# A bidirectional state-space stage whose step multiplications are spread over two engines, in a long single-core pipeline

## The diff under test

In four of the 32 steps of a turn (5, 13, 21, 29) the row of B comes from DRAM by a broadcast DMA into the step's decay buffer, GpSimd multiplies it by `dx` there, and ScalarE writes the decay into `B_ps` instead; TensorE's copy and VectorE's multiplication of these steps fall away, and the scan reads the two operands with their places swapped. The rows stored to DRAM per direction are 64 instead of 32. TensorE adds a product to `y_ps` three steps late instead of two, and the gate moves by one step. In the graph attention, the order of the two score tiles of a slot is turned over where the maxima before it were of the first head. In the edge stage the 64 indirect writes come first, wait for the first two VectorE results only, and the indirect read comes behind them.

```diff
--- before.py
+++ after.py
@@ -64,13 +64,23 @@
     ALU, ACT = mybir.AluOpType, mybir.ActivationFunctionType
     TURNS = LAYERS * PAIRS
     STEPS = 2 * NST
+    ASIDE = (5, 13, 21, 29)
     DEEP = 4
-    PE_SHIFT, SHIFT = 3, 4
+    PE_SHIFT, SHIFT, LATE = 3, 4, 3
 
     pe_s = Steps("xc var fold xp cf cb dt0 BC0 rest0 low0 dt1 BC1 rest1 D0 low1 D1")
     act_s = Steps("xc sq lnv rstd fold A_exp D A_neg xn xp cf_abs cf_relu cf_exp cf_ln cb_abs cb_relu cb_exp cb_ln "
                   "dt_abs0 dt_relu0 dt_exp0 dt_ln0 C_copy0 B_hi0 B_mid0 B_parts0 "
                   "dt_abs1 dt_relu1 dt_exp1 dt_ln1 C_copy1 B_hi1 z B_mid1 B_parts1")
+    def inside(step):
+
+        turn, k = step
+        return turn * (STEPS - len(ASIDE)) + k - sum(m < k for m in ASIDE)
+
+    def aside(turn, k):
+
+        return turn * len(ASIDE) + sum(m < k for m in ASIDE)
+
     pool_s = Steps("xhat u0 u1 delta0 dx0 delta1 dx1")
 
     with ExitStack() as ctx:
@@ -97,7 +107,7 @@
         u, delta, dx = some("u", [P, L]), some("delta", [P, L]), some("dx", [P, L])
         Bpart = [sb(f"Bpart_{d}", [96, L], bf16) for d in range(2)]
         digit = sb("digit", [96, L], bf16)
-        Crow = some("Crow", [2 * NST, L])
+        BCrow = some("BCrow", [4 * NST, L])
         dA, hst, hC, Cb = (some(n, [P, L], DEEP) for n in ("dA", "h", "hC", "Cb"))
 
         pp = ctx.enter_context(nc.psum_tensor("pp", [P, L], fp32))
@@ -111,6 +121,7 @@
         c_stored = [sem(f"c_stored{i}") for i in range(2)]
         c_here = [sem(f"c_here{i}") for i in range(DEEP)]
         gated, updated, sel_set = sem("gated"), sem("updated"), sem("sel_set")
+        aside_here, aside_decay, aside_dbu = sem("aside_here"), sem("aside_decay"), sem("aside_dbu")
 
         halves = [slice(0, HALF), slice(HALF, L)]
 
@@ -143,7 +154,7 @@
                 def store_rows(d, t):
 
                     sp.wait_ge(act_done, act_s.after(f"C_copy{d}", t))
-                    sp.dma_start(c_rows[d, :, :], Crow[d][:, :]).then_inc(c_stored[d], 16)
+                    sp.dma_start(c_rows[d, :, :], BCrow[d][:, :]).then_inc(c_stored[d], 16)
 
                 def fetch(k, t):
 
@@ -151,8 +162,15 @@
                     if n == 0:
                         sp.wait_ge(c_stored[d], t * 16 + 16)
                     for i in range(2):
+                        row = c_rows[d, (2 + i) * NST + n:(2 + i) * NST + n + 1, :].broadcast_to([C, L])
+                        sp.dma_start(Cb[k % DEEP][i * C:(i + 1) * C, :], row).then_inc(c_here[k % DEEP], 16)
+
+                def fetch_aside(k):
+
+                    d, n = dir_of(k)
+                    for i in range(2):
                         row = c_rows[d, i * NST + n:i * NST + n + 1, :].broadcast_to([C, L])
-                        sp.dma_start(Cb[k % DEEP][i * C:(i + 1) * C, :], row).then_inc(c_here[k % DEEP], 16)
+                        sp.dma_start(dA[k % DEEP][i * C:(i + 1) * C, :], row).then_inc(aside_here, 16)
 
                 def turn(t, last_turn):
 
@@ -165,6 +183,9 @@
                                              ).then_inc(par_loaded, 16)
                         if k == 27 and not last_turn:
                             store_rows(0, t + 1)
+                        if k + DEEP in ASIDE:
+                            sp.wait_ge(scanned, t * STEPS + k + 1)
+                            fetch_aside(k + DEEP)
                         if k + DEEP >= STEPS and last_turn:
                             continue
                         sp.wait_ge(prod_ready, t * STEPS + k + 1)
@@ -290,18 +311,18 @@
 
                     t, k = at(it, j)
                     s = it * STEPS + j
-                    if not (last_turn and k >= STEPS - 1):
+                    if not (last_turn and k >= STEPS - 1) and k + 1 not in ASIDE:
                         if k == NST - 1:
                             after_act("B_parts1", t)
                         elif k == STEPS - 1:
                             after_act("B_parts0", t + 1)
                         pe.wait_ge(scanned, s)
                         copies(k + 1)
-                    if j >= 2:
-                        if k == 2:
+                    if j >= LATE:
+                        if k == LATE:
                             pe.wait_ge(gated, t + 1)
-                        pe.wait_ge(prod_ready, s - 1)
-                        add_y((k - 2) % STEPS)
+                        pe.wait_ge(prod_ready, s - LATE + 1)
+                        add_y((k - LATE) % STEPS)
                     prepare_backward(t, k)
                     if not last_turn:
                         prepare_next(t + 1, k)
@@ -319,7 +340,7 @@
                         position(it, j, False)
                 for j in range(PE_SHIFT, STEPS):
                     position(TURNS - 1, j, True)
-                for k in (STEPS - 2, STEPS - 1):
+                for k in range(STEPS - LATE, STEPS):
                     pe.wait_ge(prod_ready, (TURNS - 1) * STEPS + k + 1)
                     add_y(k)
 
@@ -355,7 +376,7 @@
                 def rows(t, d):
 
                     after_pe(f"BC{d}", t)
-                    done(A(Crow[d][:, :], pp[96:P, :], ACT.Copy))
+                    done(A(BCrow[d][:, :], pp[C:P, :], ACT.Copy))
                     done(A(digit[:, :], pp[0:96, :], ACT.Copy))
 
                 def second_digit(t, d):
@@ -431,6 +452,11 @@
                     d, n = dir_of(k)
                     A(dA[k % DEEP][:, :], delta[d][:, :], ACT.Exp, scale=negA[:, n:n + 1]).then_inc(decay_ready, 1)
 
+                def decay_aside(k):
+
+                    d, n = dir_of(k)
+                    A(B_ps[k % 2][:, :], delta[d][:, :], ACT.Exp, scale=negA[:, n:n + 1]).then_inc(aside_decay, 1)
+
                 def position(t, k, last_turn):
 
                     s = t * STEPS + k
@@ -439,12 +465,17 @@
                         if ahead == NST:
                             after_pool("delta1", t)
                         elif ahead == STEPS:
-                            act.wait_ge(decay_ready, s + DEEP - 1)
+                            act.wait_ge(decay_ready, inside((t + 1, 0)))
+                            act.wait_ge(aside_decay, aside(t + 1, 0))
                             A(negA[:, :], next_negA[:, :], ACT.Copy).then_inc(a_ready, 1)
                             act.wait_ge(a_ready, t + 2)
                             after_pool("delta0", t + 1)
+                        if ahead % STEPS not in ASIDE:
+                            act.wait_ge(scanned, s)
+                            decay(ahead)
+                    if k + 1 in ASIDE:
                         act.wait_ge(scanned, s)
-                        decay(ahead)
+                        decay_aside(k + 1)
                     prepare_backward(t, k)
                     if not last_turn:
                         prepare_next(t + 1, k)
@@ -501,20 +532,28 @@
                         pool.wait_ge(y_added, s - DEEP + 1)
                     G.tensor_tensor(hC[k % DEEP][:, :], hst[k % DEEP][:, :], Cb[k % DEEP][:, :], ALU.mult).then_inc(prod_ready, 1)
 
+                def input_aside(t, k):
+
+                    own(f"dx{dir_of(k)[0]}", t)
+                    pool.wait_ge(aside_here, aside(t, k) * 32 + 32)
+                    G.tensor_tensor(dA[k % DEEP][:, :], dx[dir_of(k)[0]][:, :], dA[k % DEEP][:, :], ALU.mult).then_inc(aside_dbu, 1)
+
                 def prepare_backward(t, k):
                     if k == 4:
-                        pool.wait_ge(decay_ready, t * STEPS + 1)
+                        pool.wait_ge(decay_ready, inside((t, 1)))
                         softplus(delta[1], t, "dt_ln1", 1)
                     elif k == 6:
                         own("delta1", t)
-                        pool.wait_ge(dbu_ready, t * STEPS + 1)
+                        pool.wait_ge(dbu_ready, inside((t, 1)))
                         done(G.tensor_tensor(dx[1][:, :], delta[1][:, :], u[1][:, :], ALU.mult))
 
                 def prepare_next(t, k, running=True):
                     def read_by_forward(sem_):
 
                         if running:
-                            pool.wait_ge(sem_, (t - 1) * STEPS + NST)
+                            pool.wait_ge(sem_, inside((t - 1, NST)))
+                            pool.wait_ge(aside_decay, aside(t - 1, NST))
+                            pool.wait_ge(aside_dbu, aside(t - 1, NST))
 
                     if k == 12:
                         after_act("rstd", t)
@@ -541,6 +580,8 @@
 
                     t, k = at(it, j)
                     output_part(k, it * STEPS + j, first=j < SHIFT)
+                    if k + 3 in ASIDE:
+                        input_aside(t, k + 3)
                     prepare_backward(t, k)
                     if not last_turn:
                         prepare_next(t + 1, k)
@@ -567,18 +608,24 @@
             def _(dve):
                 V = nc.vector
 
-                def input_part(k, s):
-
-                    dve.wait_ge(b_ready, s + 1)
+                def input_part(t, k):
+
```

(54 more changed lines are left out.)

## The program it belongs to

```python
# L0, per layer and direction: 64 channels, 16 states, 8 images
delta, Bm, Cm = jnp.split(dbc, [32, 48], axis=-1)
delta = softplus(delta @ dtp_w.T + dtp_b)
dA  = jnp.exp(delta[..., None] * A)
dBu = delta[..., None] * Bm[:, :, None, :] * x[..., None]
def step(h, inputs):
    dA_t, dBu_t, C_t = inputs
    h = dA_t * h + dBu_t
    return (h, jnp.einsum('bdn,bn->bd', h, C_t))
# block: x1 * z + x2 * z + skip   (forward and backward direction, z = silu)

# L2_attn: 4 heads, 16 x 1024 tokens
attention = softmax(leaky_relu(Wh Wh^T * scale));  h_prime = attention @ Wh

# L2_ffn: graph attention over 262144 edges; a_dst = (h * att_dst).sum(-1) is read per edge target
```

## Baseline

| | |
|---|---|
| time, median of 3 runs | 11369.32 us (11369.17 to 11371.18) |
| the profiled execution | 11358.76 us, span 11357.0 us |
| busy: PE / DVE / ACT / POOL | 6731.6 / 7344.1 / 4840.0 / 7217.3 us |
| busy in 400 to 5700 us: PE / DVE / ACT / POOL | 4291.45 / 5090.89 / 3241.52 / 4224.13 us |
| granted TensorE clock, mean over the span | 0.815 |

### Profiler output for the unedited kernel

One profiled execution on the slowest core, in us unless ns is written; L12 is line 12 of the kernel. 1 busy time (PEld: TensorE's weight loads), 2 busy tenths in 40 slices (PEclk: granted clock), 3 DMA queues, 4 the chain that ended last, 5 costly groups with the idle time before them and its releaser, 6 DMA issues. The chain is left out here.

```text
span 11357.0 us, 84355 instructions
## 1 busy us (share of the span) xinstructions
PE 6731.6 (59%) x21767; PEld 2845.1 (25%) x21767; DVE 7344.1 (65%) x5616; ACT 4840.0 (43%) x5351; POOL 7217.3 (64%) x4635
## 2 busy tenths in 40 slices
PE   0178888888888888888887879930000000000569
PEld 0133333333333333333333323310000000000432
DVE  8779999999999999999995357731111111112334
ACT  0066666666666666666662346621111111110123
POOL 0078888888888888888885320027777777775037
PEclk8599999999999999999998889965555555555569
DMA  0155555555555555555552000012222222220022
GB/s 9 22 140 156 154 156 154 157 154 156 154 156 153 157 153 156 154 155 157 154 155 59 1 10 1 1 5 40 18 18 18 18 18 18 18 18 8 3 55 89
DMA packets 388257, 959.57 MB, mean 84 GB/s; under 512 B 124306, under 2 KB 159762, under 8 KB 385762
## 3 DMA queue, kind: packets, MB, share of 16 engines
q1 hardware_dynamic: 303106, 930.62, 29.9%
q0 software_dynamic: 75808, 26.27, 5.4%
q10 hardware_dynamic: 9216, 1.05, 0.1%
HBM read 905.27 MB, written 50.92 MB: 84 GB/s over the span
## 5 line engine op out<-in xcount | busy, mean ns | idle before, releaser
L502 POOL TENSOR_TENSOR hC<-h,Cb 128x1024 f32<-128x1024 f32 x1536 | 3609.3, 2357 | 933.5 <-DVE h L581 932.1
L581 DVE TENSOR_TENSOR_SCAN h<-dA,B_ps 128x1024 f32<-128x1024 f32 x1536 | 3512.5, 2287 | 68.1
L285 PE MATMUL y_ps<-hC,con 128*128 128x512 f32 x6144 | 2908.9, 595 | 92.6 <-DVE gz L587 56.9
L432 ACT ACTIVATE dA<-delta,negA 128x1024 f32<-128x1024 f32 x1536 | 1762.8, 1148 | 1836.5 <-DVE h L581 1835.9
L2529 POOL DMA_INDIRECT g_got<-scratch_node,g_idx x2048 | 1947.0, 951 | 614.4 <-issue 614.4
L573 DVE TENSOR_TENSOR B_ps<-dx,B_ps 128x1024 f32<-128x1024 f32 x1536 | 1856.3, 1209 | 89.0 <-PE B_ps L279 89.0
L2545 PE MATMUL g_ps_y<-g_wout,g_hid 128*128 128x64 f32 x512 | 126.0, 428 | 2249.0 <-ACT g_hid L2585 2249.0
L285 PEld LDWEIGHTS y_ps<-hC,con 128*128 128x128 f32 x6144 | 1137.4, 189 | 1126.0 <-issue 739.0
L279 PE MATMUL B_ps<-Bpart,sel 96*128 96x512 bf16 x3072 | 925.2, 383 | 676.3 <-DVE h L581 675.1
L2615 DVE TENSOR_TENSOR g_e<-g_tgt,g_got 128x128 f32<-128x128 f32 x64 | 27.0, 422 | 1762.3 <-DMA g_got<-scratch_node,g_idx 1762.3
L2569 ACT ACTIVATE g_w_ps<-g_w 128x128 f32<-128x128 f32 x64 | 18.0, 281 | 1941.6 <-DVE g_r L2630 1941.6
(11 more groups left out here) (472 smaller groups left out, 10011.7 us busy)
## 6 DMA issues: line engine op xcount, KB each, us to landing
Cb<-scratch_c_rows SPq DMA_DIRECT2D x3072, 256.0 KB, 3.9
g_got<-scratch_node,g_idx POOLq DMA_INDIRECT x2048
eb_share<-scratch_gate_rows SPq DMA_DIRECT2D x128, 256.0 KB, 3.5
scratch_edge<-g_out SPq DMA_DIRECT2D x64, 384.0 KB, 2.4
par<-in_ssm SPq DMA_DIRECT2D x48, 395.5 KB, 5.1
scratch_c_rows<-Crow SPq DMA_DIRECT2D x96, 128.0 KB, 3.7
scratch_place<-s_zero SPq DMA_DIRECT2D x4, 1024.0 KB, 10.5
g_tgt<-scratch_place SPq DMA_DIRECT2D x1, 4096.0 KB, 21.4
```

What stands on the lines that cost most here:

```text
L285: last = nc.tensor.matmul(y_ps[:, hs], con[:, K_ID:K_ID + P], hC[k % DEEP][:, hs], start=(k == 0), stop=(k == STEPS - 1))
L432: A(dA[k % DEEP][:, :], delta[d][:, :], ACT.Exp, scale=negA[:, n:n + 1]).then_inc(decay_ready, 1)
L502: G.tensor_tensor(hC[k % DEEP][:, :], hst[k % DEEP][:, :], Cb[k % DEEP][:, :], ALU.mult).then_inc(prod_ready, 1)
L581: V.tensor_tensor_scan(hst[k % DEEP][:, ::step], dA[k % DEEP][:, ::step], B_ps[k % 2][:, ::step], 0.0, ALU.mult, ALU.add).then_inc(scanned, 1)
```

## Expected

The prediction took VectorE to bound the state-space stage. It summed 227 us there, 35 us in the edge stage and 10 us in graph attention to 272 us, so 11369 became about 11097 us, range 11050 to 11175 us.

## Timing with the edit

The kernel now needs 0.86% more time.

| | before | after |
|---|---|---|
| time, median | 11369.25 us (8 runs) | 11467.77 us (8 runs, 11453.02 to 11480.57) |
| span of the profiled execution | 11357.0 us | 11451.7 us |
| granted TensorE clock, mean over the span | 0.815 | 0.798 |
| first scan to last scan of the state-space stage | 622.13 to 6023.34 us | 622.78 to 6183.45 us |

The changed kernel is slower: ratio 1.0086, 95% interval 1.0075 to 1.0097, 98 us. The state-space stage became 159.5 us longer; everything behind it became about 65 us shorter.

The account below looks back on a forecast made before the run.

Parts of the forecast that it names:

- was to give 227 us: State-space stage: 192 multiplications of 1.209 us leaving VectorE, 232 us, less 5 us for small stalls.
- strongest counter-case: State-space stage: aside products late, VectorE waits some 6 us per turn, 288 us, about 11385 us; chance of slower 0.02.
- lag by up to about 2.6 us: State-space stage, steps 18 to 26: six extra operations put GpSimd behind the scans by up to about 2.6 us.
- adding of products three steps late: State-space stage: lets TensorE's copies run on over GpSimd's lag of up to about 2.6 us.
- the ordinary step as unchanged at 3.50 us: State-space stage: a VectorE step costs a scan of 2.287 us and a multiplication of 1.209 us.
- a multiplication fewer: State-space stage: four VectorE multiplications fewer in each of 48 turns, 1.209 us each, save 232 us.
- GpSimd's room: State-space stage: with four more products GpSimd is busy about 104 us of a turn of about 107.6 us; tight.
- The check that the fourth aside product would be ready in time: State-space stage: it must end some 7 us after scan 26 and should end after about 6.2 us.
- 35 us were forecast: Edge stage: GpSimd's writes start at about 7549 instead of 7584.7 us, about 35 us saved.
- The order of the score tiles: Graph attention: score matmuls may overlap the maxima before them, where ScalarE waits 245.6 us; estimated gain 10 us.

## Review

### Why the prediction was wrong

It forecast 11097 us, 272 us less than before; the measured time is 11467.77 us, 98 us more. The state-space stage was to give 227 us and cost 160.

**The main cause is that the rows of B for the aside steps (5, 13, 21 and 29, whose multiplication by B was moved to GpSimd) arrived late, step 13's above all.** SyncE issues its transfers in order, and the fetch of that row stood behind fetches that wait for GpSimd's products, a store and the load of the parameters; in one turn read closely it was issued 4.2 us after its buffer was free and landed 6.7 us later. VectorE's interval from scan 12 to scan 13 was 5.57 us where the other aside steps took 2.20 us, which over 47 turns is 158 us. With nothing changed but these fetches put one step earlier, the kernel took 11233.77 us instead of 11467.77 us, 234 us less (157 us of them at scan 13 and 73 us at step 21's row, below), and was faster than the one before. This is the step of the prediction that failed first: its sum gave the row's way from DRAM no time at all. It named a late row only in its strongest counter-case, at 6 us of waiting per turn for aside products. The interval of the one late product grew by 3.4 us per turn; that the growth at scans 13 and 23 together was 6.6 us is partly luck, as the other 3.2 us have the second cause.

**The second cause is the chain from scan 20 to the copy of step 23.** The prediction said that GpSimd would lag by up to about 2.6 us around steps 18 to 26 and that TensorE's adding of products three steps late would let the copies run on over that lag. The lag was there (in one turn read closely, the product of step 21 started 3.5 us after its scan had ended, and 2.7 us with the rows fetched earlier), but the later adding does not help: TensorE does not wait there for a product `hC` but for `u`, which GpSimd computes behind the product of step 20 and which TensorE's `dt` matmuls need ahead of the copy. The kernel before already lost 1.03 us per turn at this point. With the aside steps the interval from scan 22 to 23 went from 4.48 to 7.67 us, 150 us over 47 turns. The traces divide them into three parts (estimates, from the intervals of single turns). About 58 us are step 21's own saving, which could not be had: with the rows fetched earlier, and in turns in which TensorE kept its full clock of 2.4 GHz, scan 23 came 11.1 us after scan 20, and 11.0 us before the change, although a multiplication had been taken out between them. About 36 us are the late row of step 21: at full clock the interval was 6.14 us, and 5.38 us with the rows earlier. About 56 us are the clock: after the wait for `u` TensorE was granted 1.2 GHz for a while in 40 of 47 turns instead of 12, the four `dt` matmuls took 3.4 instead of 1.98 us there, and the interval was 1.8 us longer after the change and 1.4 us before it. With step 21 put back as before, the interval was 4.90 us and the kernel took 11401.37 us.

**The third is a register instruction.** The prediction took the ordinary step as unchanged at 3.50 us. It became 3.53 instead of 3.445 us in 20 steps of a turn and a little longer in four more, together 2.0 us per turn and 93 us over 47 turns, because the counts per turn (28 and 32) no longer share a register and one is computed between the multiplication and the scan. With counts of 32 throughout, these steps took 3.45 us; with the waits only put in another order they stayed at 3.54 us. Taken away alone it gave back only 25 us, since the two waits above took most of the rest; with the rows earlier and step 21 as before the change the same edit was worth 80 us by the intervals.

**What held.** Where its interval is looked at alone, a multiplication fewer is worth what was said, and a little more: intervals of 2.2 instead of 3.45 us at four steps are 5.05 us per turn, 237 us, against 232 us forecast; step 21's quarter of it is lost again two steps on. The account closes: 158 + 150 + 93 - 237 = 164 us, where the stage became 159.5 us longer (the averages leave out the first and last turns). GpSimd's room was counted rightly as a sum: with the rows earlier it did the same work in turns of 111.2 us. The check that the fourth aside product would be ready in time was right as well, as it ended 5.1 us after scan 26 and was needed 7.0 us after it; it was made for the one step and not for step 13, whose fetch meets the stores, and not for the other things that the same queue has to deliver. In the edge stage 35 us were forecast and 33.1 us came. The order of the score tiles was put at 10 us and gave 27.4 us, a term mis-sized to the low side. These two parts alone, without the state-space part, took 11301.15 us, 59 us below the kernel before.

**What would have shown it.** SyncE's timeline before the change, at the step where it stores rows and loads parameters, and VectorE's intervals by step: the one odd interval of 4.48 us (apart from the one that holds the gate, the others are 3.45 or 3.53 us) names the place where time taken from VectorE shortly before is not gained.

What is not settled: the three parts of the 150 us are read from one execution of each kernel, and why the lower clock was granted in 40 turns and not in 12 stays open, as waits for `u` of the same 2.62 us went with 12 such turns before the change, 27 with the rows earlier and 29 with step 21 as before. How much of the late row of step 13 is the fetches of C in front of it and how much the store and the load was not run apart. The later adding of products was not run by itself, nor was an order in which TensorE copies the row for step 23 ahead of its `dt` matmuls.

### What to carry to other kernels

When work moves from the engine that sets the pace to another, follow the other engine's queue to everything else it delivers, step by step: the sum of its load said that there was room, and the larger part of the loss came from two single places where something in an in-order queue stood in front of what VectorE needed. Time taken out between two ends of a chain that runs over other engines is not gained: look for such a chain before choosing which step to lighten (step 21 was worth nothing here, even with its row in time). A new transfer with a deadline belongs in front of the transfers without one. And shortening one engine's steps gives little while another wait still sets the turn: the edit of the counts was worth 25 us while the two waits stood and 80 us once they were gone.

### What the runs showed of the hardware

- A register instruction between a multiplication and a scan on VectorE cost 0.088 us per step (3.53 against 3.445 us), and 3.54 us remained with the scan's waits in another order. In the kernel before, the only four such steps of the loop were the only four long ones.
- The transfer of a row broadcast into 64 partitions (256 KB) took a median of 5.4 us from issue to landing in the new transfers (4.7 to 6.8 us in 3000 to 3920 us), where the fetches of C had 3.9 us before; issued one step earlier, the new ones took a median of 4.1 us. A step needs two of them, and each holds SyncE for about 0.6 us. The Trainium skill says that waits on semaphores happen on the issuing sequencer before a transfer is handed over ("DMA: Bandwidth & Descriptors", Anatomy of one DMA — SWDGE (gpsimd) path); this trace agrees: SyncE issued the fetches of C at 3095.75 us, when GpSimd's product of step 8 was done, and the row of step 13 behind them, 4.2 us after its own buffer was free.
- The scan took 2287 ns with the decay in SBUF and the driven term in PSUM, and 2266 to 2271 ns with the two swapped: no price for the exchange.
- After its wait for `u` (2.6 us on average before the change, 3.5 us after it) TensorE was granted the lower of its two clocks, 1.2 GHz, in 12 of 47 turns before and in 40 after; four matmuls of 128x512 in float32 then took 3.4 instead of 1.98 us.
